# A two-layer graph network: per-node work of the first layer moved from two stages of its own into the first gather loop

## The chip, the cores and the metric

One NeuronCore of a Trainium2 chip runs the whole program, written by hand in Bass: five engines (TensorE, VectorE, ScalarE, GpSimd, SyncE) that run their own instruction lists and meet only at semaphores. In the rows they are PE (PEld for its weight loads), DVE, ACT, POOL and SP. The metric is the device time of one launch in microseconds, lower is better. All data is float32.

## The reference

A graph of 12,500 nodes with 256 features and 200,000 edges; the edges are sorted by `dst`, and `dst` is 12500·u² for uniform u, so low nodes have many edges and high ones few.

```python
h = relu(layernorm(x))                      # h0
mean = segment_sum(h[src], dst) / max(deg, 1)
x = x + h @ W_self.T + b_self + mean @ W_neigh.T        # x1
h = relu(layernorm(x))                      # hin
# two graph attention layers on h; the first begins with the projection z = h @ W0,
#   el = sum(z * al0), er = sum(z * ar0)
# attention logits leaky_relu(el[src] + er[dst]), softmax over the edges of a dst, sum of z[src] * alpha,
# residual, bias, elu; then the same with W1, al1, ar1, b1
out = x + h_after_two_layers
```

## The kernel before

Nodes are cut into 98 tiles of 128 (`NT`), edges into 98 chunks of 2048 (`NCH`), a chunk into 4 quads of 512, a quad into 4 tiles of 128 edges.

**Preparation** (lines 273 to 497). Edge lists are loaded, turned and written as tables. The last block of it makes `src_tab` (per chunk 128 x 16 source indices), `negrel` (the one-hot's offsets, kept in SBUF for all chunks) and `side` (two 0/1 columns per quad: a quad's sums fall into two neighbouring node tiles, `base` and `base + 1`). `rounds_i` is the largest number of tiles that any quad spans beyond those, plus one; every loop over the chunks is run that many times. A `nc.Block()` ends when all its engines have ended.

**h0 stage** (lines 523 to 605): layer norm and relu of x, stored to `h0_tab`.

**Gather loop** (`aggregate`, lines 610 to 1268, three times: "sage" on `h0_tab`, then "gat0" and "gat1" on `z_tab`). Each chunk's rows come by 16 indirect DMAs (line 747), issued by POOL, each for 128 rows, into one of three slots (`SLOTS`). POOL may refill a quad of a slot when TensorE has summed the quad that lay there three chunks earlier (`sums`). ACT makes one-hot matrices two chunks ahead (lines 778, 781); TensorE waits for all rows of a chunk and multiplies quad after quad (line 890: 4 matmuls of 128 x 128 by 128 x 257, two instructions each); DVE adds the result to `acc`, which holds all 98 tiles in SBUF, once for each of the two tiles (line 1050). The sage loop has a passenger: tile n's self term `x + b_self + h0 @ W_self.T`, done in chunk n (lines 668 to 692, 895 to 913, 1068 to 1078) and stored to `x1_tab`. SP loads indices three chunks ahead and the self rows. The order on each engine is the order in which `chunk` of that engine calls its steps. The gat loops have other passengers (attention weights).

**Two node stages behind the sage loop.** First (lines 1276 to 1431): for each tile the mean (line 1329), two transposes (1376), copy (1411), product with `W_neigh` (1386), the sum with `x1_tab`'s rows (1335), statistics (1337, 1343), rows stored back; then rstd of all tiles. Second (`node_stage("norm", ...)`, lines 1433 to 1746): rows of `x1_tab` loaded again, relu (1536) to `hin_tab`, two transposes (1710), copy (1465), product with `W0` and the attention vectors (1721), copies (1559, 1642, 1643) and a store to `z_tab`; POOL clears `acc` meanwhile (1740). Loads and stores are halves of 7 tiles.

**Semaphores of a stage** are kept in a list that only grows, and SP clears all of that list after each gather loop and each node stage (`clear_stage_sems`, line 105): 22 after the sage loop, 45 after the norm stage, 86 from the end of gat0 on.

```python
for q in range(QUADS):
    if not peeled:
        pool.wait_ge(s["sums"], g.q + QUADS * c - QUADS * SLOTS + q + 1)
    for t in range(q * QT, q * QT + QT):
        pool.indirect_dma_start(slots[:, k, t, 0:width], None, table, ...)
```

Of the kernel before, what the change touches and what calls it, by code (L numbers as in the profile page):

```python
# [35 lines left out]
NPAD = NT * P  # L36
LAST_ROWS = NODES - (NT - 1) * P
# [23 lines left out]
PAD_NODE = NPAD - 1  # L61

# [21 lines left out]
def gnn_kernel(nc, x, src, dst, w_neigh, w_self, b_self,  # L84
               w0, al0, ar0, b0, w1, al1, ar1, b1, out):
    ctx = ExitStack()
    with ctx:
# [29 lines left out]
        z_tab = dram("z_tab", (NPAD, ROW))  # L117
        x1_tab = dram("x1_tab", (NPAD, D))
        hin_tab = dram("hin_tab", (NPAD, D))
        src_tab = dram("src_tab", (NCH + 1, P, CT), I32)  # L120
# [9 lines left out]
        negrel = sb("negrel", [P, NCH * CT])  # L130
        idx = sb("idx", [P, UNROLL, CT], I32)
        base_row = sb("base_row", [1, (NCH + 1) * QUADS], I32)
        rounds_i = sb("rounds_i", [1, 1], I32)
# [3 lines left out]
        side = sb("side", [P, NCH * QUADS, 2])  # L137
# [9 lines left out]
        er_x = sb("er_x", [P, CT * (ROWS + 1)])  # L147
        er_raw = sb("er_raw", [P, QUADS, 2 * HEADS])
# [31 lines left out]
        mv = sb("mv", [P, NT, 2])  # L180
        stats = sb("stats", [P, GROUP, 6])
        mvg = sb("mvg", [P, GROUP, 2])
        rstd = sb("rstd", [P, NT])
        nbias = sb("nbias", [P, NT])
        deg_inv = sb("deg_inv", [P, NT])
# [86 lines left out]
        lane_ci = in_b[:, 1, 1, 0:1].bitcast(I32)  # L272
        with nc.Block() as block:
            @block.gpsimd
            def _(pool):
# [4 lines left out]
                pool.memset(eps_c[:, :], LN_EPS)  # L280
                pool.iota(lane_ci, [[1, 1]], base=0, channel_multiplier=1).then_inc(s_masks, 1)
# [154 lines left out]
        src_stage = flat[:, 4 * H:4 * H + (NCH + 1) * CT].bitcast(I32)  # L436
        with nc.Block() as block:
            @block.sync
            def _(sp):
                pv = pen_f[:, 0:CE].rearrange("c (t p) -> c t p", p=P)  # L440
                n = 0
                for h in range(HEADS):
                    sp.dma_start(pen_rows[:, h, :, 0:P], pv).then_inc(s_estore, 16)
                    with nc.allow_non_contiguous_dma(reason="a column per tile, once"):
                        for col in (P, P + 1):
# [14 lines left out]
                sp.dma_start(src_tab.rearrange("c p t -> p c t"),  # L460
                             src_stage.rearrange("p (c t) -> p c t", t=CT)).then_inc(s_src, 16)
# [15 lines left out]
            def _(dve):  # L477
                V = nc.vector
                V.memset(src_stage[:, NCH * CT:], 0).then_inc(s_sT, 1)
                for j in range(2 * CT):  # L480
                    dve.wait_ge(s_eT, j + 1)
                    to, done = ((src_stage, s_sT), (negrel[:, :], s_dT))[j % 2]
                    V.tensor_copy(to.rearrange("p (c t) -> p c t", t=CT)[:, 0:NCH, j // 2],
                                  pair[j % 2][:, 0, 0:NCH]).then_inc(done, 1)
# [4 lines left out]
                V.tensor_scalar(rounds_i[:, :], old[0:1, 0:1], 1.0, None, ALU.add)  # L489
# [6 lines left out]
                V.tensor_scalar(side[:, :, 0], turn_bf, lane_col[:, 0:1], None, ALU.is_le)  # L496
                V.tensor_scalar(side[:, :, 1], turn_bf, lane_col[:, 0:1], None, ALU.is_gt)
# [25 lines left out]
        with nc.Block() as block:  # L523
            @block.gpsimd
            def _(pool):

                pool.memset(in_a[:, :, :, :], 0.0).then_inc(s_xz, 1)

                pool.memset(accf, 0.0)

            @block.sync
            def _(sp):
# [23 lines left out]
                sp.wait_ge(s_src, 16)  # L556
# [51 lines left out]
        rounds = nc.values_load(rounds_i[0:1, 0:1], min_val=1, max_val=NT)  # L608

        def aggregate(name, table, gat):  # L610
# [11 lines left out]
            sm("idx", UNROLL)  # L622
# [10 lines left out]
            else:  # L633
                sm("self_in", SLOTS)
                sm("self_stored", SLOTS)
                for n in ("self_tr", "self_cp", "self_mm", "self_bias", "self_sum"):
                    sm(n)

            with nc.Block() as block:
                @block.vector  # L640
                def _(dve):
                    if not gat:
                        nc.vector.memset(slots[:, :, :, D:D + 1], 1.0)
                    else:
                        nc.vector.memset(er_x[:, :], 0.0)
# [20 lines left out]
            with nc.Fori(0, rounds) as rnd:  # L666
                with nc.Block() as block:

                    @block.sync
                    def _(sp):  # L670
# [20 lines left out]
                        def index_load(n, b):  # L691
                            sp.dma_start(idx[:, b, :], src_tab[bass.ds(n, 1), :, :]
                                         .rearrange("c p t -> (c p) t")).then_inc(s["idx"][b], 16)

                        def load(g, c, peeled, last=False, ahead=True):
                            n = g.n + c
                            k = slot(c)
                            if not peeled:

                                sp.wait_ge(s["sums"], g.q + QUADS * c - QUADS * SLOTS + 1)  # L700
                            if ahead:
                                index_load(n + SLOTS, (c + SLOTS) % UNROLL)
# [9 lines left out]

                        for b in range(SLOTS):
                            index_load(b, b)
                        for c in range(UNROLL):
                            load(z, c, c < SLOTS)
                        with loop(sp, 1, ITER) as i:
                            g = at(sp, i)
                            for c in range(UNROLL):
                                load(g, c, False)  # L720
                        for c in range(TAIL):
                            load(at(sp, ITER), c, False, last=(c + 1 == TAIL), ahead=False)
                        if not gat:
                            for n in range(NCH - SLOTS, NCH):
                                self_store(at(sp, n // UNROLL), n % UNROLL)
                            for k in range(SLOTS):
# [5 lines left out]
                    def _(pool):  # L732
                        z = at(pool, 0)

                        def gather(g, c, peeled):
                            n = g.n + c
                            k = slot(c)
                            pool.wait_ge(s["idx"][c], 16 * g.i + 16)
                            pool.sem_inc(pool_turn, 1)
                            for q in range(QUADS):  # L740
# [5 lines left out]
                                for t in range(q * QT, q * QT + QT):  # L746
                                    pool.indirect_dma_start(  # L747
                                        slots[:, k, t, 0:width], None, table,
                                        bass.IndirectOffsetOnAxis(ap=idx[:, c, t:t + 1], axis=0),
# [14 lines left out]
                    def _(act):  # L764
                        z = at(act, 0)

                        def one_hot(g, c, q, nth=None):
# [3 lines left out]
                            if nth is None or nth * QUADS + q >= SB:  # L771

                                act.wait_ge(s["sums"], g.q + QUADS * c + q - SB + 1)
                                if gat:
                                    act.wait_ge(s["hot_t"], g.q + QUADS * c + q - SB + 1)
                            for t in range(QT):
                                col = QT * (g.q + QUADS * c + q) + t
                                nc.scalar.activation(onehot[:, b, t, :], lanes[:, :], ACT.Abs,  # L778
                                                     bias=negrel[:, bass.ds(col, 1)]).then_inc(s["wz0"], 1)
# [38 lines left out]
                        def chunk(g, c, ga=None, nth=None, left=2):  # L818
# [8 lines left out]
                            if not gat:  # L827
                                self_copy(g.n + c, nth == 0)
# [966 lines left out]
```

## Time and profile before

| | |
|---|---|
| median of 3 runs | 7032.04 us (7031.12 to 7034.42) |
| the profiled execution | 7018.55 us, its span 7016.8 us |
| busy in the span | PE 68%, DVE 52%, ACT 47%, POOL 66% |
| granted TensorE clock, mean | 0.855 |
| HBM traffic | 744.39 MB read, 107.61 MB written |

The span runs from the first to the last instruction; 1.75 us of the profiled execution's time lie around it. Busy times are of one execution. A row of the timeline merges equal neighbours on an engine: start, length, engine, line, operation, output and inputs, count, and in brackets the idle time before it and what ended it. Stage bounds used below: 258.0 us is the first indirect DMA of the sage loop, 2541.8 us the first of gat0.

### The profile page before, as it was taken

The numbers are of one execution on the slowest core, as the hardware profiler recorded it, in microseconds if no ns is written. First come the engines' busy times: TensorE is split into PE (matmuls) and PEld (weight loads), VectorE is DVE, ScalarE is ACT, GpSimd is POOL, SyncE is SP. The second block draws the span as 40 slices with busy tenths as digits, with TensorE's granted clock in tenths as the row PEclk, the third lists the DMA queues.
The fourth block names the chain that finished last, engine by engine and source line by source line (L and its number), as shares of the span: only waits on it lengthen the run. The fifth ranks groups of instructions, "written<-read, shape, count | busy, mean of one in ns | idle before, by whom it ended". The sixth has DMA issues, their size and how long they took to land. (4 is left out here: it accounts for less than half of the span.)

```text
span 7016.8 us, 107321 instructions
## 1 busy us (share of the span) xinstructions
PE 4783.9 (68%) x23193; PEld 3606.1 (51%) x23193; DVE 3648.7 (52%) x10817; ACT 3298.1 (47%) x8846; POOL 4665.8 (66%) x4762
## 2 busy tenths in 40 slices
PE   1255555555555778888888888676888888888860
PEld 0144444444444556666666666544666666666640
DVE  2212221222123646666666666585666666666668
ACT  0434443344342355555555555344555555555534
POOL 1477777777775137777777777525777777777754
PEclk9977777777777989999999999887999999999985
DMA  5544444444444664444444444343444444444436
GB/s 87 168 125 125 125 124 125 125 125 124 125 125 113 203 191 111 110 110 110 110 109 110 110 110 110 88 162 114 111 111 111 111 110 111 111 110 111 111 99 190
DMA packets 529837, 854.64 MB, mean 122 GB/s; under 512 B 157941, under 2 KB 378869, under 8 KB 529399
## 3 DMA queue, kind: packets, MB, share of 16 engines
q0 software_dynamic: 225792, 629.71, 33.1%
q1 hardware_dynamic: 303801, 222.66, 10.9%
q14 instruction: 210, 1.72, 0.1%
q8 instruction: 34, 0.56, 0.0%
HBM read 744.39 MB, written 107.61 MB: 121 GB/s over the span
## 5 line engine op out<-in xcount | busy, mean ns | idle before, releaser
L747 POOL DMA_INDIRECT slots<-z_tab,idx x3136 | 2977.3, 949 | 962.8 <-issue 945.8
L890 PE MATMUL pair<-slots,onehot 128*128 128x260 f32 (+1 forms) x9408 | 2758.6, 441 | 1125.4 <-DMA slots<-h_tab,idx 1046.5
L890 PEld LDWEIGHTS pair<-slots,onehot 128*128 128x128 f32 x9408 | 1925.5, 216 | 1548.9 <-issue 1250.1
L778 ACT ACTIVATE onehot<-lanes,negrel 128x128 f32<-128x128 f32 x4704 | 1497.6, 389 | 2383.7 <-PE pair L890 2371.9
L1050 DVE SCALAR_TENSOR_TENSOR acc<-pair,side,acc 128x260 f32 (+1 forms) x2352 | 1033.5, 480 | 1643.0 <-PE pair L890 1578.4
L747 POOL DMA_INDIRECT slots<-h_tab,idx x1568 | 1485.3, 947 | 480.3 <-issue 470.9
L1161 DVE TENSOR_TENSOR slots<-slots,ps_w 128x1040 f32<-128x1040 f32 x784 | 941.4, 1222 | 143.3 <-PE ps_w L963 140.1
L781 ACT ACTIVATE onehot<-onehot,one_c 128x512 f32<-128x512 f32 x1176 | 848.5, 722 | 38.1
L936 PE MATMUL ps_x<-w_self_neigh,er_x 128*64 128x128 f32 x6272 | 836.2, 283 | 11.0 <-ACT w_self_neigh L790 11.0
L936 PEld LDWEIGHTS ps_x<-w_self_neigh,er_x 128*64 128x64 f32 x6272 | 691.8, 140 | 121.7 <-issue 75.1
L1092 DVE COPY soft<-slots 128x64 f32<-128x64 f32 x196 | 42.6, 217 | 910.8 <-DMA slots<-z_tab,idx 907.6
L923 PE MATMUL pair<-ident,onehot 128*128 128x128 f32 x1568 | 270.4, 298 | 65.9 <-ACT onehot L781 62.5
L1689 POOL TENSOR_TENSOR slots<-slots,bias 128x1792 f32<-128x1792 f32 x28 | 141.5, 5057 | 249.8 <-DMA slots<-hin_tab 249.8
L790 ACT ACTIVATE w_self_neigh<-pair 128x512 f32<-128x512 f32 x392 | 228.6, 583 | 147.3 <-PE pair L923 147.2
L923 PE MATMUL ps_d<-ident,onehot 128*128 128x128 f32 x1568 | 272.2, 302 | 16.0 <-ACT onehot L781 2.8
L943 PE MATMUL ps_c<-ident,soft 128*64 128x128 f32 x196 | 55.7, 284 | 318.4 <-DVE soft L1092 309.5
L790 ACT ACTIVATE w_self_neigh<-ps_d 128x512 f32<-128x512 f32 x392 | 230.3, 588 | 72.6 <-PE ps_d L923 72.6
L923 PEld LDWEIGHTS ps_d<-ident,onehot 128*128 128x128 f32 x1568 | 209.5, 158 | 95.5 <-issue 74.4
L923 PEld LDWEIGHTS pair<-ident,onehot 128*128 128x128 f32 x1568 | 175.9, 148 | 101.8 <-issue 85.0
L943 PEld LDWEIGHTS ps_c<-ident,soft 128*64 128x64 f32 x196 | 21.9, 112 | 387.2 <-issue 386.8
L805 ACT ACTIVATE soft<-ps_x 64x128 f32<-64x128 f32 x196 | 53.3, 272 | 249.8 <-PE ps_x L936 249.8
L949 PE MATMUL ps_c<-ends,head_mask 64*4 64x32 f32 x392 | 45.7, 200 | 176.6 <-DVE ends L1107 176.6
(180 smaller groups left out, 4173.9 us busy)
## 6 DMA issues: line engine op xcount, KB each, us to landing
slots<-z_tab,idx POOLq DMA_INDIRECT x3136
slots<-x_tab SPq DMA_DIRECT2D x42, 896.0 KB, 6.3
z_tab<-slots SPq DMA_DIRECT2D x28, 924.0 KB, 4.5
slots<-h_tab,idx POOLq DMA_INDIRECT x1568
hin_tab<-slots SPq DMA_DIRECT2D x28, 896.0 KB, 6.8
slots<-hin_tab SPq DMA_DIRECT2D x28, 896.0 KB, 5.2
h_tab<-slots SPq DMA_DIRECT2D x14, 896.0 KB, 4.9
soft<-h_tab SPq DMA_DIRECT2D x98, 128.0 KB, 3.0
```

The costliest lines, as they stand in the source:

```text
L747: pool.indirect_dma_start(slots[:, k, t, 0:width], None, table, bass.IndirectOffsetOnAxis(ap=idx[:, c, t:t + 1], axis=0),).then_inc(s["row ...
L778: nc.scalar.activation(onehot[:, b, t, :], lanes[:, :], ACT.Abs, bias=negrel[:, bass.ds(col, 1)]).then_inc(s["wz0"], 1)
L781: nc.scalar.activation(onehot[:, b, :, :], onehot[:, b, :, :], ACT.Relu, bias=one_c[:, 0:1], scale=-1.0).then_inc(s["onehot"], 1)
L790: nc.scalar.activation(hotT[:, q % 2, :], turned[q % 2], ACT.Copy).then_inc(s["hot_c"], 1)
L805: nc.scalar.activation(er_sb[:, :], er_at, ACT.Copy).then_inc(s["er_copied"], 1)
L890: last = T.matmul(banks[(QUADS * c + q) % BANKS][:, 0:cols_in], onehot[:, b, t, :], slots[:, k, q * QT + t, 0:cols_in], start=(t == 0), st ...
L923: last = T.transpose(turned[q % 2][:, t * P:t * P + P], onehot[:, hot_buf(c, q), t, :], ident[:, :])
L936: last = T.matmul(er_at, er_x[:, i * ROWS:(i + 1) * ROWS], hotT[:, q % 2, t * P:t * P + P], start=(i == 0), stop=(i == CT - 1))
L943: T.transpose(el_at, el_cols[:, :], ident[:, :]).then_inc(s["el_rows"], 1)
L1050: V.scalar_tensor_tensor(out=to, in0=banks[(QUADS * c + q) % BANKS][:, 0:cols_in], scalar=side[:, bass.ds(g.q + QUADS * c + q, 1), w], in1 ...
L1161: V.tensor_tensor(v, v, w.unsqueeze(3).broadcast_to([P, QT, HEADS, HD + 1]), ALU.mult).then_inc(s["scaled"], 1)
L1689: pool.tensor_tensor(v, v, bias[2 if final else layer][:, :].unsqueeze(1) .broadcast_to([P, HALF, D]), ALU.add).then_inc(s["bias"], 1)
```

## The change

The mean, norm and first projection of a node tile are done in the sage loop's chunks as soon as the tile has all its edges, and the two node stages go. Each chunk has two places for tiles (`PAIRS = 2`); a place without a finished tile works on one of two spare tiles (numbers 98 and 99; the tables get 256 rows more for them, zeroed once). `slot_row` says which tile each place takes. It is worked out by DVE in the preparation: before chunk c, tiles below `base_row` of the chunk's first quad are done, at most c - 1, and at most two are taken per chunk. The first 96 tiles (`DONE`) go this way if `rounds_i` is 1 and the count reaches 96 (`keep`); otherwise the sage loop runs one round more, in which every place of the rounds before is spare. Tiles 96 and 97 are done in a block behind the loop. Chunk constants (`src_tab`, `negrel`, `side`) become one record of 40 numbers per partition and chunk, loaded into a ring of six; so ACT's first one-hot of a chunk waits for the record, and SP waits for `added` of a whole chunk where it waited for the first quad's `sums`.

```diff
-        src_tab = dram("src_tab", (NCH + 1, P, CT), I32)
+        rec_tab = dram("rec_tab", (NCH + 1, P, REC), I32)
...
+                sp.wait_ge(s_dT, CT)
+                sp.wait_ge(s_side, 2)
+                sp.dma_start(rec_tab.rearrange("c p w -> c p w"), rec_stage_i).then_inc(s_src, 16)
...
+                then(V.tensor_copy(cap, cap_i))
+                then(V.tensor_copy(ready, base_row[:, 0:NCH * QUADS:QUADS]))
+                then(V.tensor_scalar(cap, cap, 0.0, None, ALU.max))
+                then(V.tensor_tensor(ready, ready, cap, ALU.min))
+                then(V.tensor_tensor_scan(upto[0][:, 1:], twos, ready, 0.0, ALU.add, ALU.min))
+                then(V.tensor_tensor_scan(upto[1][:, 1:], twos, cap, 0.0, ALU.add, ALU.min))
...
+                for m in range(PAIRS):
+                    for i in range(2):
...
+                        then(V.tensor_tensor(room, upto[i][:, 1:], upto[i][:, 0:NCH], ALU.subtract))
...
+                sp.wait_ge(s_xz, 2)
+                for tab in (x1_tab, hin_tab):
+                    sp.dma_start(tab[NPAD:NTAB, :].rearrange("(t p) d -> p t d", p=P),
+                                 accf[:, 0:2 * D].rearrange("p (t d) -> p t d", t=2)).then_inc(s_src, 16)
+                sp.wait_ge(s_src, 48)
...
+            def means(dve, n, tiles, first=False):
...
+                    V.tensor_scalar(node_deg[:, m:m + 1], acc_cols(tiles[m], D, 1), 1.0, None, ALU.max)
+                V.reciprocal(node_deg[:, :], node_deg[:, :]).then_inc(s["node_inv"], 1)
+                    V.tensor_scalar(node_mean[:, m, :], acc_cols(tiles[m], 0, D), node_deg[:, m:m + 1], None, ALU.mult)
+                    V.tensor_copy(acc_cols(tiles[m], 0, AW), zero_c[:, 0:1].broadcast_to([P, AW]))
...
                             if not peeled:
-                                sp.wait_ge(s["sums"], g.q + QUADS * c - QUADS * SLOTS + 1)
+                                sp.wait_ge(s["added"], 2 * (g.q + QUADS * (c - SLOTS + 1)))
...
+                        def node_moves(n, first=False, last=False):
...
+                                z_store(sp, n - 1, tiles[0:PAIRS])
+                            x1_h_store(sp, n, tiles[0:PAIRS])
+                            sp.wait_ge(s["node_xout"], 16 * PAIRS * n + 16 * PAIRS)
+                            if not last:
+                                x1_load(sp, tiles[PAIRS:])
```

The order of one chunk n on each engine afterwards (new steps marked +; n-1 is the chunk before):

```
TensorE  quad 0, + 4 transposes of relu rows (n-1), self transposes, quad 1, + 8 products z (n-1), quad 2,
         + 4 transposes of means (n), self products, quad 3, + 8 products W_neigh (n)
VectorE  + means and zeroing of acc (n), adds 0 and 1, + z tails (n-1), self bias, adds 2, self sum, adds 3,
         + x1 sum, statistics, rstd (n)
ScalarE  one-hot 0, + copy (n-1), self copy, one-hot 1, + 2 z copies (n-1), one-hot 2, + copy (n), one-hot 3,
         + sqrt, 2 relus (n)
SyncE    (for n-3) record and self loads as before, + 2 z stores, 4 stores of x1 and hin, a wait for x1, 2 loads of x1
```

A product is two instructions, as in the quads. Behind the loop a block does the same steps once for tiles 96 and 97, and all semaphores are cleared again. The list gets 23 names more.

## Rows read from the trace of the kernel before

**Rows 1.** Busy time by stretch: sage loop, between the loops, gat0; clock, DMA share, GB/s last.
```profile
258.00:2220.00 1962.00, 1013.55 (x3686) 820.89 (x3686) 405.05 (x970) 791.51 (x2052) 1484.68 (x1568) 0.76 0.43 125
2220.00:2541.80 321.80, 246.11 (x1214) 188.43 (x1214) 184.27 (x714) 125.09 (x302) 23.12 (x6) 0.92 0.63 203
2541.80:4600.00 2058.20, 1697.80 (x8912) 1255.18 (x8912) 1343.11 (x4022) 1087.99 (x2987) 1504.62 (x1575) 0.91 0.41 108
```

**Rows 2.** Line 747's instructions: ns min/median/max, first and last start in us.
```profile
L747 POOL DMA_INDIRECT slots<-z_tab,idx x3136: 942/946/1196, 2541.8 to 6774.2; - x196
L747 POOL DMA_INDIRECT slots<-h_tab,idx x1568: 942/946/1211, 258.0 to 2219.6; - x196
```

**Rows 3.** Timeline, TensorE in one chunk of the sage loop.
```profile
1501.67 3.51 PE L890 MATMUL pair<-slots,onehot 128*128 128x257 f32 x8 [8.83 <-DMA slots<-h_tab,idx]
...
1505.02 0.38 PE L902 MATMUL ps_x<-ident,soft 128*128 128x128 f32 x2
...
1505.23 3.63 PE L890 MATMUL pair<-slots,onehot 128*128 128x257 f32 x16
...
1508.70 1.03 PE L911 MATMUL ps_w<-w_self_neigh,soft 128*128 128x256 f32 x4
```

**Rows 4.** Timeline, GpSimd and VectorE in a chunk of gat0.
```profile
3526.12 0.94 POOL L747 DMA_INDIRECT slots<-z_tab,idx  x1 [0.30 <-issue]
3526.40 0.22 DVE L1092 COPY soft<-slots 128x64 f32<-128x64 f32 x1 [5.93 <-DMA slots<-z_tab,idx]
...
3527.36 0.95 POOL L747 DMA_INDIRECT slots<-z_tab,idx  x1 [0.31 <-issue]
```

**Rows 5.** Groups between the loops: busy us, mean ns of one, idle before.
```profile
L1536 ACT ACTIVATE slots<-slots,nbias,rstd 128x256 f32<-128x256 f32 x98 | 57.7, 592 | 22.0 <-DMA slots<-x_tab 10.5 <-issue 5.8 <-DMA hin_tab<-slots 5.6
...
L1337 DVE BATCH_NORM_STATS2 stats<-slots 128x6 f32<-128x256 f32 x98 | 41.9, 427 | 3.4
L1465 DVE COPY onehot<-pair 128x256 f32<-128x256 f32 x98 | 41.6, 425 | 62.2 <-PE pair L1710 62.1
...
L1329 DVE TENSOR_SCALAR onehot<-acc,deg_inv 128x256 f32 x70 | 23.6, 337 | 4.7 <-DVE mv L1345 3.0 <-DMA slots<-x_tab 1.8
...
L1642 DVE COPY slots<-ps_d 128x4 f32<-128x4 f32 x49 | 7.5, 154 | 7.0 <-ACT slots L1559 5.9 <-PE ps_d L1721 0.8
...
L1429 DVE SCALAR_TENSOR_TENSOR nbias<-mv,rstd 128x98 f32<-128x98 f32 x1 | 0.3, 260 | 0.0
```

**Rows 6.** DMA issues: count, KB each, median us from issue to landing.
```profile
soft<-h_tab SPq DMA_DIRECT2D x98, 128.0 KB, 3.0
x_tab<-soft SPq DMA_DIRECT2D x98, 128.0 KB, 1.9
```

**Rows 7.** Timeline, end of the preparation.
```profile
130.91 0.42 DVE L497 TENSOR_SCALAR side<-slots,lane_col 128x392 f32<-128x392 f32 x1
131.60 3.08 POOL L527 MEMSET slots<- 128x3584 f32 x1 [129.07 <-POOLq L437]
```

**Rows 8.** Timeline from the last chunk's rows to the first gather of gat0.
```profile
2225.35 3.47 PE L890 MATMUL pair<-slots,onehot 128*128 128x257 f32 x8 [11.97 <-issue]
...
2235.25 0.88 DVE L1050 SCALAR_TENSOR_TENSOR acc<-pair,side,acc 128x257 f32 x2 [1.36 <-PE pair L890]
2236.42 0.12 POOL L1251 MEMSET carry<- 4x36 f32 x1 [15.84 <-POOLq L667]
...
2239.64 0.23 POOL L1261 IOTA slots<- 128x128 int32 x1 [3.11 <-ACTq L1258]
...
2528.12 0.37 SPq L1501 DMA_DIRECT2D z_tab<-slots  x1
...
2541.82 0.97 POOL L747 DMA_INDIRECT slots<-z_tab,idx  x1 [3.80 <-DMA idx<-src_tab]
```

**Rows 9.** Timeline, end of gat1: the same two POOL instructions around the clear.
```profile
6801.58 0.12 POOL L1251 MEMSET carry<- 4x36 f32 x1 [26.46 <-POOLq L667]
6808.78 0.23 POOL L1261 IOTA slots<- 128x128 int32 x1 [7.08 <-ACTq L1258]
```

More of the change, by code:

```diff
@@ new lines, in _, with then @@
+                row = [0]
+                def then(ins):
+                    row[0] += 1
+                    ins.then_inc(s_row, 1)
+                    dve.wait_ge(s_row, row[0])
+                rows = in_a[0:1, 1, 2:6, :].rearrange("p t d -> p (t d)")
+                twos, cap, ready = (rows[:, i * P:i * P + NCH] for i in range(3))
+                upto = [rows[:, (3 + i) * P:(3 + i) * P + NCH + 1] for i in range(2)]
+                room = rows[:, 5 * P:5 * P + NCH]
+                keep = rows[:, 6 * P:6 * P + 4]
@@ L664, in hot_buf, with tile_rows, slot_tiles @@
                 return (QUADS * c + q) % SB
-            with nc.Fori(0, rounds) as rnd:
+            def tile_rows(tab, tile):
+                return tab[bass.ds(tile * P, P), :]
+            def slot_tiles(eng, at_, count):
+                return nc.values_load_multi_w_load_instructions(
+                    slot_row[0:1, bass.ds(at_, count)], [eng.engine], min_val=0, max_val=NT + PAIRS - 1,
+                    skip_runtime_bounds_check_because="written as a tile number, at most a spare one")[1]
@@ new lines, in z_tails @@
+            def z_tails(dve, n, tiles):
+                V = nc.vector
+                dve.wait_ge(s["node_zc"], PAIRS * n + PAIRS)
+                for m in range(PAIRS):
+                    V.tensor_copy(node_z[:, m, AW:ROW], ps_z[m][:, D:D + HEADS]).then_inc(s["node_tail"], 1)
+                    V.tensor_copy(er_nodes[:, bass.ds(tiles[m] * HEADS, HEADS)],
+                                  ps_z[m][:, D + HEADS:D + 2 * HEADS]).then_inc(s["node_tail"], 1)
+            with nc.Fori(0, rounds if gat else sage_rounds) as rnd:
@@ L830, in chunk @@
                                 one_hot(g2, c2, 1, nth2)
+                            if not gat and nth != 0:
+                                z_copies(act, g.n + (c - 1), nth == 1)
+                            if ahead:
                                 if gat:
@@ L866, in _ @@
                             chunk(at(act, ITER), c, left=TAIL - 1 - c)
+                        if not gat:
+                            h_copy(act, NCH - 1)
+                            z_copies(act, NCH - 1)
                     @block.tensor
@@ L1186, in chunk @@
                             base = bases(g, c)
+                            start = first and c == 0
+                            if not gat:
+                                if start:
+                                    tiles = slot_tiles(dve, 0, PAIRS)
+                                else:
+                                    tiles = slot_tiles(dve, PAIRS * (g.n + (c - 1)), 2 * PAIRS)
+                                    dve.wait_ge(s["added"], 2 * (g.q + QUADS * c))
+                                means(dve, n, tiles[-PAIRS:], start)
                             if more:
@@ L1199, in chunk @@
                             if not gat:
+                                if not start:
+                                    z_tails(dve, g.n + (c - 1), tiles[0:PAIRS])
                                 self_bias(g, c, n)
@@ L1255, in aggregate @@
                 clear_stage_sems()
+            ends_at = [DONE + m for m in range(PAIRS)]
             s_back = sem(f"{name}_back")
```

458 lines of the change are left out of this document (281 added, 177 removed).

## The prediction

> **What bounds the kernel now.** I read the table by stretch first, to see which engine paces each stage. In the sage loop [rows 1] every engine but GpSimd is idle half of the time or more: TensorE is busy 1013.55 of 1962.00 us, VectorE 405.05, ScalarE 791.51, and GpSimd's 1484.68 are 1568 indirect DMAs and nothing else. Line 747's own list [rows 2] says the rest: 946 ns each with a minimum of 942, from 258.0 to 2219.6 us, so one issue per (2219.6 - 258.0)/1567 = 1.252 us and a chunk of 16 per 20.03 us. GpSimd issues without a break, and the loop lasts as long as its issues. In one chunk's timeline [rows 3] TensorE waits 8.83 us for rows and then runs: the first quad in 3.51 us, the next two in 3.63 together (1.82 each). The granted clock of the loop is 0.76 [rows 1], a mix of the two levels (1.2 and 2.4 GHz), and the burst starts low and goes high after that first quad. TensorE's burst ends some 10 us after the rows came. As a slot is refilled three chunks after it was filled, the refill waits for a sum made some 35 us before; the issues have that much slack.
>
> Between the last issue, which ends at 2219.6 + 0.95 = 2220.6, and the first gather of gat0 at 2541.82 [rows 8] lie 321.2 us in which GpSimd issues nothing. That stretch is on the path in full: gat0 reads `z_tab`, which its last stage writes.
>
> **The change, part by part.**
>
> *Preparation.* VectorE works out `slot_row` after `side`, whose second half ends at 131.33; the next block starts at 131.60 [rows 7], so VectorE is what this block waits for, and what is added is on the path. It is 33 steps that each wait for the one before: 24 on a row of up to 99 numbers (0.26 by line 1429 [rows 5], whose rows are as long), two scans (taken at twice that), seven on single numbers (0.154 by line 1642 [rows 5], the smallest copy there): 24 x 0.26 + 2 x 0.52 + 7 x 0.154 = 8.4; with the waits I take 9.5. Behind the h0 stage SP zeroes the spare rows by two DMAs of 256 KB and waits for them: two issues of 0.37 and a landing between those of 128 KB, 1.9 and 3.0 [rows 6], 3.2 us. One memset more and one register load: 1 (estimate). Sum **+14**, bounds 9 to 22. The store of records is 2 MB where it was 0.8, but lies under the h0 stage: 0.
>
> *The sage loop.* Per chunk TensorE gets 8 transposes (4 pairs of 0.38) and four groups of four product instructions (1.03 each) [rows 3]: 1.5 + 4.1 on 1013.55/98 = 10.3, so **16.0 of 20.03 us**. VectorE gets two means (0.337), two zeroings and an x1 sum of 512 (four times 0.425, line 1465 as nearest), two statistics (0.427) and eleven small steps (0.154) [rows 5]: 4.9 on 4.1, 9.0 us. ScalarE gets two copies, two z copies, a root and two relus, seven at no more than 0.592 [rows 5]: 4.1 on 8.1, 12.2 us. None reaches 20.03. The steps are chained, though: from the rows' arrival TensorE's list ends at 16.0 (each copy that it needs from ScalarE has a quad of 1.82 in front of it), x1 sum, statistics, root and scale take about 2.6, the relus 1.2: near 20. What waits for the relus, the transposes of chunk n-1 behind quad 0 of chunk n, stands 3.5 us after the next arrival, at 23.5. So the chain has 3.5 us to spare, and the issues have their 35 behind that.
>
> SP's queue gets 8 DMAs and three waits per chunk. Loads of chunk n, the index record of n+3 and the self rows now stand behind the last add of chunk n-3 (some 15 us after its rows' arrival where it was 4) and are needed two chunks later. Behind them SP waits for the relus and for the x1 store (1.9), then loads x1 for the next chunk, which lands (3.0) about 26 us after the arrival, 6 us into the next chunk; the x1 sum needs it at 16. In the gat loops the same later wait delays the tables of weights, wanted a chunk later. All of this I cost at 0; with the cover gone a late load costs up to 3.0 a chunk. The traffic grows by 8 x 128 KB per chunk, 52 GB/s on 125; between the loops 203 GB/s went at a DMA share of 0.63 [rows 1], so gathered rows may land later, but the issues don't wait for that.
>
> Whether GpSimd's issue gets slower beside a busier VectorE the sage loop can't show. gat0 does: VectorE is busy 1343.11 of 2058.20 us there [rows 1], and the median of an issue is 946 ns in both [rows 2]. The bounds are 0 and the time in which VectorE's new steps from SBUF to SBUF run, 2 x 0.337 + 2 x 0.425 = 1.5 us a chunk, 149 in all. The nearest row is a VectorE copy of that kind [rows 4]; it lies wholly inside an issue, which takes 0.94 us, and the next issue starts 1.24 us after it. I take 0. The loop **+0**, bounds 0 and half a microsecond a chunk, 49, for what is left of the two.
>
> *Behind the loop.* Counted from 2220.6. The last rows start TensorE 4.7 us later [rows 8]; the chain to the relus is 20; transposes 0.8, copy 0.6, products 2.1, z copies 0.85, tails 0.6; two z stores 0.7 and landing 1.9: 32.2. From the last add's end, 2236.13, to the next block, 2239.64 [rows 8], is 3.5; VectorE's five further steps for the places add 1.1, the longer list of semaphores 1.4 (below): 38.2. Tiles 96 and 97 with nothing beside them: means, transposes, products 5.4 (4.4 at the high clock, 6.4 at the low), to the relus 3.8, to the z stores' issue 6.7, waits 1: 55. The last z store's issue to the first gather was 2541.82 - 2528.12 = 13.7 [rows 8], with the landing of a half group of tiles; two tiles land some 2.6 sooner: 11. So 321 become 66, **-255**, bounds 55 and 90 for the 66.
>
> *Later stages.* A clear of 22 names stands between two GpSimd steps 3.22 us apart [rows 8], one of 86 names between the same steps 7.20 apart [rows 9]: 0.062 a name. 23 names more, in three later clears: 3 x 1.4 = **+4**.
>
> Sum: 14 + 0 - 255 + 4 = -237. Against the profiled execution: 7018.55 - 237 = 6782. The runs shown are 13 us above that execution in the median, so I forecast 7032 - 237 = **6795 us**.
>
> **The rivals.**
>
> *The chain of a chunk becomes the bound.* Copies that come late, semaphore latencies that I left out, or x1 landing late stretch the chain by some 4.5 us, to 21 us a chunk: 98 x 1 = +96, **6891**. For it: about forty waits are added per chunk and the spare is 3.5 us. Against: TensorE's list is 16.0, and bursts that follow each other sooner start at the high clock, as gat0 shows with 0.91 at 82% busy [rows 1]. Chance 0.09.
>
> *GpSimd is held off by VectorE.* Each mean and each zeroing of `acc` stops the issue while it runs: 98 x 1.5 = 149, **6944**. For it: no step of that kind and size runs beside GpSimd now. Against: a shorter one costs nothing [rows 4]. Chance 0.05.
> The Trainium skill states such a rule in SBUF — State Buffer, Who interferes with whom: a copy or tensor_scalar from SBUF to SBUF in a two-port mode and GpSimd lock each other out of a shared port for a whole instruction, and descriptors for GpSimd's DMAs are then not written. By that rule the time would be this rival's, 6944; the trace does not agree [rows 4]: neither the 0.22 us copy nor the 0.94 us issue was lengthened.
>
> *Slower than before: TensorE at the low clock throughout.* If the added small products, with gaps between them, kept the clock low, the quads would take 4 x 3.51 = 14.0 and the rest, 7.0 at the high level, 3.51/1.82 = 1.93 times that, 13.6: 27.6 us a chunk, (27.6 - 20.03) x 98 = +742, **7537**. It decides from 20.03 + 237/98 = 22.4 us a chunk. Against: today's bursts, half as long, reach the high level after one quad [rows 3]. Chance 0.03.
>
> *It does not do what it says.* If 96 tiles are not reached, a second pass over all chunks follows: 98 x 20.03 = 1963 more, **8758**. With dst = 12500·u², the first edge of chunk 97 is rank 198,656 of 200,000: node 12,333, tile 96.3, and the chunks before it finish at most 1.99 tiles each, under two. That one pass suffices today 1568 = 98 x 16 issues show [rows 2]. Chance 0.02.
>
> **How the numbers follow.** The forecast has 0.81. Its bounds: -266 + 9 + 4 = -253, 6779, and -231 + 22 + 6 + 49 = -154, 6878; rounded outward a little, 6772 to 6880, which leaves out most of the first rival and all the others. A measurement here tells about 0.2% (14 us) from no change. Faster by more: 0.81 + 0.09 + 0.05, less 0.01 for what may shrink them, 0.94; slower: 0.03 + 0.02; within: 0.01.
>
> **What would show it.** Line 747's first group should again be 1568 issues at 946 ns and 1962 us long, starting near 272; first gather of gat0 about 66 us behind the last issue; TensorE 16 us busy a chunk with a granted clock above 0.76. Wrong if TensorE's idle time in the loop is no longer ended by gathered rows, if GpSimd's idle between issues is ended by line 890, if an issue's mean is over 0.98 us, or if there are 3136 issues of the first kind.

## The result and the profile after

| | before | after | ratio |
|---|---|---|---|
| median, 4 runs each | 7031.58 us | 6803.41 us | 0.9675 [0.9663, 0.9687] |
| the profiled execution | 7018.55 us | 6798.54 us | |

The forecast was 6795 us and the range 6772 to 6880. In one and the same kernel the median gather issue is 946 ns in some executions and 949 in others, which over 4704 issues is 14 us; the first profile of after (949) and that of before (946) are not alike in this, so where a few us matter, a second profile of after, at 946 ns, is used.

Busy time by stretch of the kernel after (columns as in [rows 1]): the sage loop, between the loops, gat0.

```profile
260.20:2226.80 1966.60, 1447.32 (x6002) 1193.32 (x6002) 816.82 (x2707) 1085.65 (x2729) 1488.85 (x1567) 0.85 0.60 177
2227.80:2294.60 66.80, 29.90 (x98) 22.29 (x98) 15.76 (x62) 10.33 (x26) 0.77 (x5) 0.60 0.20 53
2294.60:4360.00 2065.40, 1699.24 (x8909) 1259.13 (x8910) 1340.77 (x4021) 1088.27 (x2986) 1511.81 (x1575) 0.90 0.40 109
```

Against [rows 1] the sage loop has TensorE at 1447 where it was 1014 us, VectorE at 817 where it was 405, ScalarE at 1086 where it was 792, and its length is still that of GpSimd's issues. The 322 us behind it are 67. The granted clock of the loop rose from 0.76 to 0.85.

Line 992's issues (747 in [rows 2]), the sage loop of the first profile, then sage, gat0 and gat1 of the second:

```profile
L992 POOL DMA_INDIRECT slots<-h_tab,rec x1568: 942/949/1191, 260.2 to 2226.8; - x196
...
L992 POOL DMA_INDIRECT slots<-h_tab,rec x1568: 942/946/1171, 259.9 to 2222.9; - x196
L992 POOL DMA_INDIRECT slots<-z_tab,rec x1568: 942/946/1192, 2290.2 to 4257.3; - x196
L992 POOL DMA_INDIRECT slots<-z_tab,rec x1568: 942/946/1192, 4566.1 to 6534.5; - x196
```

With these and the same row of before (gat0 there 2541.8 to 4507.6, gat1 4810.0 to 6774.2) the 230.3 us between the spans of the two executions at 946 ns (7016.8 and 6786.5) are split: start +1.9, sage loop +1.4, behind it 322.2 to 67.3 = -254.9, gat0 +1.3, between gat0 and gat1 302.4 to 308.8 = +6.4, gat1 +4.2, from the last issue to the end 242.6 to 252.0 = +9.4.

One chunk's timeline of after, TensorE and the steps around it:

```profile
1507.67 3.44 PE L1150 MATMUL pair<-slots,onehot 128*128 128x257 f32 x8 [5.91 <-DMA slots<-h_tab,rec]
...
1510.94 0.60 PE L828 MATMUL pair<-ident,er_x 128*128 128x128 f32 x4
...
1513.71 1.16 PE L837 MATMUL ps_c<-wz,node_lhs 128*128 128x264 f32 x4 [0.21 <-ACT node_lhs L793]
...
1520.37 1.89 PE L819 MATMUL ps_d<-w_self_neigh,node_lhs 128*128 128x256 f32 x8
...
1522.40 0.69 DVE L866 TENSOR_TENSOR node_in<-node_in,ps_d 128x512 f32<-128x512 f32 x1 [0.75 <-PE ps_d L819]
...
1525.11 1.09 ACT L787 ACTIVATE er_x<-node_in,node_nbias,node_rstd 128x256 f32<-128x256 f32 x2 [0.51 <-DVE node_nbias L877]
```

TensorE still waits for rows, 5.91 us where it was 8.83 [rows 3]. From the rows' arrival (1507.67) to the end of the relus (1526.20) are 18.5 us; their transposes (line 828) are due behind quad 0 of the next chunk, near 1531.

### The profile page after: what moved, and what is told of

Read it like the earlier page. It is cut to its first block and busy times, and to the rows that moved or that the text cites. A ratio compares the mean times of both kernels' runs of the same rounds, so it can differ in the third digit from the quotient of the medians.

```text
span 6796.7 us, 109120 instructions
## 1 busy us (share of the span) xinstructions
PE 5006.4 (74%) x24393; PEld 3820.7 (56%) x24393; DVE 3893.4 (57%) x11944; ACT 3479.8 (51%) x9244; POOL 4661.8 (69%) x4763
## 5 line engine op out<-in xcount | busy, mean ns | idle before, releaser
L992 POOL DMA_INDIRECT slots<-z_tab,rec x3136 | 2989.6, 953 | 963.3 <-issue 947.8
L1025 ACT ACTIVATE onehot<-lanes,rec 128x128 f32<-128x128 f32 x4704 | 1499.0, 389 | 1870.3 <-PE pair L1150 1857.3
L992 POOL DMA_INDIRECT slots<-h_tab,rec x1568 | 1489.8, 950 | 481.6 <-issue 470.5
L1323 DVE SCALAR_TENSOR_TENSOR acc<-pair,rec,acc 128x260 f32 (+1 forms) x2352 | 1032.5, 479 | 722.8 <-PE pair L1150 677.6
L819 PE MATMUL ps_d<-w_self_neigh,node_lhs 128*128 128x256 f32 x792 | 189.1, 382 | 0.7 <-ACT node_lhs L774 0.7
```

Of the source, the lines that this page charges most:

```text
L819: last = nc.tensor.matmul(ps_d[:, m * D:m * D + D], node_lhs[:, (2 * m + i) * P:(2 * m + i) * P + P], wnT[:, i, :], start=(i == 0), stop=( ...
L1323: V.scalar_tensor_tensor(out=to, in0=banks[(QUADS * c + q) % BANKS][:, 0:cols_in], scalar=rec_f[:, c, 2 * CT + 2 * q + w:2 * CT + 2 * q + ...
```

## The experiments

"The changed kernel" without more is its second profile, taken on one chip with three of the kernels below: 6787.55 us, ratio 0.9672 [0.9659, 0.9685].

**The changed kernel again.** No edit.

> The changed kernel itself, beside the kernels below. If the 3 ns an issue (949 against 946 in the median, 18 us over the three loops) belong to the execution that was profiled, the median issue is 946 ns here and the three loops are 4 to 7 us shorter each than in its first profile, the kernel about 230 us shorter than before. If they belong to the change, the median issue is 949 ns again and the ratio 0.9675 as measured first.

The median issue was 946 ns, the loops 3.6, 4.8 and 2.7 us shorter than in the first profile, and the ratio the same. So the 3 ns are no part of the change. The last run of this study showed it from the other side: an edit that doesn't touch the loops had a median of 949 again.

**The record alone.**

```diff
-        idx = sb("idx", [P, UNROLL, CT], I32)
-        negrel = sb("negrel", [P, NCH * CT])
-        side = sb("side", [P, NCH * QUADS, 2])
+        rec = sb("rec", [P, UNROLL, REC], I32)
...
-                sp.wait_ge(s["sums"], g.q + QUADS * c - QUADS * SLOTS + 1)
+                sp.wait_ge(s["added"], 2 * (g.q + QUADS * (c - SLOTS + 1)))
```

> The kernel of before with the records alone: one 40-word record a chunk in place of the index load and the two resident tiles of constants, and none of the node work moved. Theory A (the 3 ns that each gather's issue became longer in the changed kernel come with the record, whose index column has a stride of 160 bytes): about 18 us longer than before over the three loops, 7049 us, issue means of 949 to 953 ns. Theory B (the 3 ns are not the record's): 7031 us within 4, issue means of 946 to 949 ns. Under both the stretch behind the first loop stays at 321 us: none of the gain is the record's.

7028.84 against 7017.60 us, ratio 1.0016 [1.0006, 1.0026], median issue 946 ns, loops of 1961.7, 1964.6 and 1965.7 us. So the record brings nothing and costs the loops nothing; theory B holds for them. Against the first profile of before, this one is longer elsewhere: 4.5 us from the cast of `turn_tab`'s rows to the first statistics of x (below), 7.5 between the sage loop and gat0 (329.7 us, not the 321 expected), 3 behind gat1. Why stages that it doesn't touch took longer stays open.

**Indices from a tile of their own.**

```diff
+        idx = sb("idx", [P, UNROLL, CT], I32)
...
+                            sp.dma_start(idx[:, b, :], rec_tab[bass.ds(n, 1), :, 0:CT]
+                                         .rearrange("c p w -> (c p) w")).then_inc(s["rec"][b], 16)
...
-                                        bass.IndirectOffsetOnAxis(ap=rec[:, c, t:t + 1], axis=0),
+                                        bass.IndirectOffsetOnAxis(ap=idx[:, c, t:t + 1], axis=0),
```

> The changed kernel with the gather's indices read from a compact tile of their own, which a second small load a chunk fills. Theory A (the record's stride or offset lengthens each issue by 3 ns): about 18 us shorter than the changed kernel, 6785 us, issue means back at 946 to 949 ns in all three loops. Theory B (something else, or variation from one execution to another): 6803 us within 4, issue means of 949 to 953 ns.

6787.41 us, ratio 0.9668 [0.9652, 0.9684], median 946 ns. Taken alone that looks like theory A; beside the changed kernel's 6787.55 us at 946 ns it is no difference, and A falls.

**Eight more copies per chunk on VectorE**, from the second chunk on, into a tile that nothing reads.

```diff
+                for m in range(8):
+                    dve.wait_ge(s["node_spare"], 8 * (n - 1) + m)
+                    V.tensor_copy(spare[:, :], zero_c[:, 0:1].broadcast_to([P, AW])).then_inc(s["node_spare"], 1)
```

> The changed kernel with eight more zero copies of 260 columns a chunk on VectorE, SBUF to SBUF, right behind the two that clear the accumulators. They take 0.25 to 0.32 us each, 2.0 to 2.6 us a chunk, where VectorE has 3 to 4 us of waiting for the first sums. Theory (the loop is as long as GpSimd's issues, and VectorE's copies don't hold GpSimd off): 6803 us within 8, loop 1966 us, issue mean about 950 ns. Rival (GpSimd is held off while VectorE copies from SBUF to SBUF): 196 to 255 us longer, 6999 to 7058 us, the issue mean or the idle time between issues grown by 0.12 to 0.16 us an issue.

6794.78 us, ratio 0.9681 [0.9665, 0.9697], median issue 946 ns (the run with the index tile, on the same chip, took 6787.41). The loop is 1972.6 us long, 9.6 more than the changed kernel's 1963.0, and GpSimd's busy time 1495.17 us, 9.5 more than 1485.67: all of it lies inside the issues. Timeline, GpSimd and VectorE:

```profile
1509.51 0.94 POOL L997 DMA_INDIRECT slots<-h_tab,rec  x1 [0.30 <-issue]
...
1510.76 1.00 POOL L997 DMA_INDIRECT slots<-h_tab,rec  x1 [0.30 <-issue]
1510.86 2.67 DVE L863 COPY spare<-zero_c 128x260 f32<-128x260 f32 x8
1512.06 0.96 POOL L997 DMA_INDIRECT slots<-h_tab,rec  x1 [0.31 <-issue]
1513.33 1.01 POOL L997 DMA_INDIRECT slots<-h_tab,rec  x1 [0.30 <-issue]
```

An issue beside the copies takes 0.02 to 0.07 us longer; 2.67 us of copies cost a chunk 9.6/98 = 0.10 us. The rival, that they cost their own length, falls.

**The mean products four and ten times.**

```diff
-                for m in range(PAIRS):
+                for m in range(4 * PAIRS):
+                    m %= PAIRS
                     for i in range(2):
                         last = nc.tensor.matmul(ps_d[:, m * D:m * D + D],
```

(10 in place of 4 in the longer one, which ran first.)

> The changed kernel with the four mean products of a chunk done ten times instead of once: 9 times about 0.95 us of TensorE, +8.5 us a chunk. Theory (a chunk's work may grow until the round trip from one chunk's second transposes to the next one's, 14.8 of 20.07 us, fills a chunk's issues): 14.8 + 8.5 = 23.3 us a chunk, 3.2 x 98 = +316 us, about 7120 us, TensorE waiting for nothing that a gather brings; less if the granted clock rises with the work. Rival 1 (the whole chain from a chunk's rows to its relus, 18.5 us, must fit a chunk): 27 us a chunk, +680 us, about 7480 us. Rival 2 (the loop is bound by the issues whatever the node work): 6803 us.

> The changed kernel with the four mean products of a chunk done four times instead of once: 3 rounds of 1.68 us more (a round is eight passes; ten rounds in the run before took 16.8 us), +5.0 us a chunk. Theory (what must fit into a chunk's 20.07 us is the round trip over the second transposes, 14.8 us): 14.8 + 5.0 = 19.8 us, still covered: within 10 us of the changed kernel. Rival 1 (the chain from a chunk's rows to its relus, 18.5 us, must fit): 23.5 us a chunk, +340 us. Rival 2 (any TensorE work added costs its length): +494 us.

Ten times: 7850.73 us, in one execution. Four times: 6803.38 us, ratio 0.9697 [0.9682, 0.9712]. Issues and what GpSimd waited for in the run with ten, TensorE's second transposes (of the relu rows, line 829 here) of two chunks with the ten rounds between them, then the sage loop by engine and the same transposes with four:

```profile
L993 POOL DMA_INDIRECT slots<-h_tab,rec x1568: 940/946/1212, 260.4 to 3191.7; - x196
...
its engine sat idle before it (us, times) until:
  PE pair L1151: 981.1, 121
```
```profile
1514.11 0.66 PE L829 MATMUL pair<-ident,er_x 128*128 128x128 f32 x4 [2.27 <-ACT er_x L787]
...
1523.17 17.43 PE L820 MATMUL ps_d<-w_self_neigh,node_lhs 128*128 128x256 f32 x80
...
1544.60 0.66 PE L829 MATMUL pair<-ident,er_x 128*128 128x128 f32 x4 [2.27 <-ACT er_x L787]
```
```profile
260.00:2230.70 1970.70, 1756.28 (x8318) 1475.87 (x8319) 815.89 (x2700) 1077.30 (x2728) 1493.39 (x1567) 1.00 0.60 176
```
```profile
1512.81 0.66 PE L829 MATMUL pair<-ident,er_x 128*128 128x128 f32 x4 [1.27 <-ACT er_x L787]
...
1532.94 0.66 PE L829 MATMUL pair<-ident,er_x 128*128 128x128 f32 x4 [1.20 <-ACT er_x L787]
```

Both expectations mis-sized the edit. The x8 of the chunk's timeline is one round of products, not two, and the second expectation's 1.68 us a round was read off a row that shows 77 of the 80 instructions of ten rounds. Ten rounds take 17.43 us and one 1.89, so a round more is (17.43 - 1.89)/9 = 1.73 us, nine are 15.5 and three 5.2.

With ten, the second transposes of two chunks are 30.49 us apart (32.0 in one chunk of six, where they themselves take 1.11 us in place of 0.66), and 30.49 - 15.54 = 14.95: the round trip over the second transposes, as the theory had it (14.8). Rival 1 would make it 18.5 + 15.5 = 34.0. It is not TensorE's own work that fills the chunk either, as TensorE still waits 2.27 us of each for the relus. GpSimd now waits for TensorE's sums. So 20.04 - 14.95 = 5.1 us a chunk are spare (20.04 is 16 issues of the changed kernel's second profile).

Three rounds are 5.2 and just fill that: 14.95 + 5.18 = 20.13 us, and the second transposes of that run are 20.13 us apart. The loop grew by 7.7 us, which is 0.08 a chunk, not by 340 or 494. Those 7.7 lie in the issues (1493.39 against 1485.67 us); GpSimd waited for the sums once, for 0.3 us, so how the issues came to keep TensorE's pace is open. In all, this kernel is 15.8 us longer than the changed one, where at most 10 were expected: another 9 lie behind the loop, 76.5 where 67.3 were, where the block for tiles 96 and 97 does the same products with no cover.

**Short clears**: each clear gets the names that its own stage used.

```diff
-                    for handle in shared.values():
-                        sp.sem_clear(handle)
+                    for n in names:
+                        sp.sem_clear(shared[n])
```

> The changed kernel with each clear going over the semaphores that its own stage used, not over all that any stage has named so far: 22 names fewer behind the two last tiles, 39 behind the second loop, 90 behind the middle stage, 62 behind the third loop, 90 behind the last. Theory (the clears are serial and grow with the list): 303 names at 0.062 us, -19 us, at most 0.11 us each, -33 us; the clear at the end of the third loop 12.6 us down to about 6. Rival (the growth of the late stages is variation from one execution to another): 0, and the late stages as long as in the changed kernel beside it.

6768.49 us, ratio 0.9647 [0.9634, 0.966], 19.1 us shorter than the changed kernel beside it. Timeline around the clear at the end of gat1, as in [rows 9], the changed kernel and then this one:

```profile
6559.09 0.12 POOL L1550 MEMSET carry<- 4x36 f32 x1 [23.65 <-ACTq L1524]
6571.96 0.23 POOL L1561 IOTA slots<- 128x128 int32 x1 [12.75 <-ACTq L1558]
```
```profile
6550.23 0.12 POOL L1552 MEMSET carry<- 4x36 f32 x1 [23.58 <-ACTq L1526]
6557.30 0.23 POOL L1563 IOTA slots<- 128x128 int32 x1 [6.95 <-ACTq L1560]
```

12.87 us for 109 names, 7.07 for 52. (The count in the expectation is a little high: 22, 34, 86, 57 and 86 names fewer are 285, so 0.067 us each on average.) There is no fixed price per name: the same 52 take 4.92 us behind gat0 and 7.07 behind gat1, and before took 7.20 there for 86.

The late stages are now 300.5 us (4257.2 to 4557.7) and 240.9 (6525.7 to 6766.6), where the changed kernel has 308.8 and 252.0 and before had 302.4 and 242.6. What grew in them, in us (a clear: between the two GpSimd steps around it, or from a stage's last store to the next memset or the end; own steps: from the IOTA behind the clear to the stage's last store):

| | before | changed kernel | short clears |
|---|---|---|---|
| four clears: behind gat0, the node stage, gat1, the last stage | 6.69, 9.80, 7.20, 9.79 | 7.23, 12.03, 12.87, 10.98 | 4.92, 6.62, 7.07, 5.77 |
| own steps of the two node stages | 239.5, 198.2 | 245.2, 203.6 | 244.7, 203.5 |

So of the 15.8 us by which the late stages grew, 9.6 are clears, and the short clears take back more than that, 18.7. The own steps grew by 11.0, which the short clears left as they were, and the rest shrank by 4.9. The kernel with the record alone has 242.4 and 202.0 for the own steps, though nothing in them was changed; why they vary is open.

**Two edits for the start**, with the short clears: the 33 steps of the list go from the end of the preparation to VectorE's start of the h0 stage (with their scratch rows in `er_x`), and the zeroing of the spare rows goes ahead of the last two stores.

```diff
+                then(V.tensor_copy(cap, cap_i))
...
                 half_stats(0, 0)
...
+                sp.wait_ge(s_xz, 2)
+                for tab in (x1_tab, hin_tab):
...
                 store(NG - 1, 0)
                 store(NG - 1, 1)
                 sp.wait_ge(s_h0[0], 16 * NG)
                 sp.wait_ge(s_h0[1], 16 * NG)
-                sp.wait_ge(s_xz, 2)
-                for tab in (x1_tab, hin_tab):
```

> The changed kernel with three edits: the short clears; the 33 short VectorE steps that make the list of finished tiles moved from the end of the preparation to the start of the first node stage, where VectorE waits some 8.5 us for the first rows of x; the zeroing of the spare rows issued before the last two stores of that stage. Theory: -8 for the list, -4 for the zeroing, -19 for the clears: 31 us shorter than the changed kernel, the first gather at 248 us in place of 260. Rival (what bounds the preparation's end is the transfer on SyncE's queue, not VectorE's steps, and the stores hide the zeroing): the first gather at 258 to 260, -19 us from the clears alone.

6783.72 us, ratio 0.9666 [0.9652, 0.9679]: 15 us longer than with the short clears alone, the first gather at 274.6 us. The timeline shows a cause that neither theory had:

```profile
126.36 3.08 POOL L550 MEMSET slots<- 128x3584 f32 x1 [123.67 <-POOLq L458]
...
126.54 2.96 DVE L622 CAST er_x<-er_x 1x98 f32<-1x98 int32 x1
...
129.38 21.83 POOL L552 MEMSET acc<- 128x26000 f32 x1
...
129.53 21.73 DVE L623 CAST er_x<-base_row 1x98 f32<-1x98 int32 x1
151.30 0.20 DVE L624 TENSOR_SCALAR er_x<-er_x 1x98 f32<-1x98 f32 x1
```

A VectorE cast of 98 numbers in one partition ended 0.05 us after GpSimd's memset that began 0.15 us before it; one line earlier the same with the shorter memset.

**The same with the memset held back** until all 33 steps are done, and, as another kernel, short clears and early zeroing with the list left where it was.

```diff
+                pool.wait_ge(s_row, 33)
                 pool.memset(accf, 0.0).then_inc(s_xz, 1)
```

> The three edits of the run before, and GpSimd's memset of the accumulators (21.8 us) held back until VectorE's list of finished tiles is written; nothing else is changed. Theory (there, VectorE's second step of the list, a 98-element copy from SBUF to SBUF in one partition, stood for 21.7 us because the memset held the port that both use; not because of its place in the stage): the copy takes 0.2 us, the list is done by 138 us, the first gather starts at 251 to 255 us in place of 274.6, and with the short clears the kernel is 22 to 31 us shorter than the changed kernel, ratio to before about 0.9635. Rival (the list is slow there for another reason, such as the loads of x that run beside it): the copy is slow again, the first gather at about 270 us or later, ratio 0.9666.

> The changed kernel with the short clears and the early zeroing of the spare rows, the list left where the change put it. Theory: -19 for the clears and -3 to -4 for the zeroing, the first gather at 256 us in place of 260, ratio to before about 0.9642. Rival (the last stores of the stage wait behind the zeroing on the same queue and the end comes no earlier): the first gather at 260 us, ratio 0.9647 as with the short clears alone.

6772.80 us, ratio 0.9641 [0.9628, 0.9655], and 6772.05 us, 0.9642 [0.9629, 0.9656]. With the memset behind the list the cast takes 0.23 us (timeline, the two steps and the first statistics of x):

```profile
135.05 0.23 DVE L624 CAST er_x<-base_row 1x98 f32<-1x98 int32 x1
...
143.06 21.77 POOL L553 MEMSET acc<- 128x26000 f32 x1 [8.10 <-DVE slot_row L645]
148.36 2.38 DVE L594 BATCH_NORM_STATS2 stats<-slots 128x6 f32<-128x256 f32 x7 [5.36 <-DMA slots<-in_x]
```

So the memset was what held it. But the first gather is at 263.6 us, and with the list in its old place at 263.7: moving the list gained nothing, and both expectations missed the clock time. What comes before the cast of `turn_tab`'s rows differs by some 6 us between executions of kernels that are alike there (it starts at 124.3 in the changed kernel, at 129.8 and 130.1 in these two), so the start is counted from that cast:

| | cast to first statistics of x | cast to first gather |
|---|---|---|
| before | 13.9 | 127.8 |
| record alone | 18.4 | 132.2 |
| changed kernel | 18.4 | 135.6 |
| list in its place, early zeroing | 18.4 | 133.6 |
| list under the loads, early zeroing | 18.6 | 133.8 |

18.4 with the list there, 18.6 with it moved, 18.4 with no list (the record alone): it is not the list that the first statistics wait for. What the four with 18.4 to 18.6 share is the store of the records, issued 1.25 us behind the cast, with the loads of x behind it; in the kernel before, a smaller store is issued with the cast. DMA issues of the kernel before and of the changed kernel (SPq is SyncE's queue; KB, median us from issue to landing):

```profile
src_tab<-slots SPq DMA_DIRECT2D x1, 792.0 KB, 11.0
```
```profile
rec_tab<-slots SPq DMA_DIRECT2D x1, 1980.0 KB, 14.8
```

3.8 us more to land and 1.25 later in the issue are, within some half a microsecond, the 4.5 by which the statistics come later. The next two runs move the store. Early zeroing gains 2.0.

**The store behind the loads**, with the list moved and with the list in place; short clears and early zeroing stay in both.

```diff
                 load(0, 0)
                 load(0, 1)
+                sp.dma_start(rec_tab.rearrange("c p w -> c p w"), rec_stage_i).then_inc(s_src, 16)
```

> The run with the list under the first load and the memset behind it, and the record's store (1980 KB) issued behind the first two loads of x instead of ahead of them. Theory (from the store's issue to the first statistics of x it is 17.1 to 17.3 us wherever the list stands, because the loads of x stand behind the store in the queues; the list alone is hidden by it): with the store behind the loads, the first statistics come about 11.5 us after the copy of turn_tab where they came 18.6 us after it: 5 to 7 us sooner, of which the store takes back some in the loop of the stage; the first gather 2 to 7 us sooner, counted from that copy, than in the run before. Rival (the loads of x take that long after the memset by themselves): no sooner.

> The run with the short clears and the early zeroing, list in its old place, and the record's store issued behind the first two loads of x. Theory: now the list's 8.3 us set when the stage begins and the loads take 5.5 us from their issue, so the first statistics come 18 us after the copy of turn_tab, as before: 0 to 1 us gained there; taken with the run beside it, neither edit gains alone, both together do. Rival (the store alone holds the loads, the list nothing): 5 to 7 us sooner here too.

6778.58 us, ratio 0.9641 [0.9628, 0.9654], and 6786.76, 0.9653 [0.9639, 0.9666]. Timeline with both moved: cast, first loads, store, first statistics.

```profile
124.20 0.36 DVE L511 CAST slots<-slots 128x392 f32<-128x392 int32 x1 [28.69 <-DMA slots<-turn_tab]
...
128.76 1.01 SPq L529 DMA_DIRECT2D slots<-in_x  x2
...
129.82 0.56 SPq L564 DMA_DIRECT2D rec_tab<-slots  x1
...
136.81 2.38 DVE L591 BATCH_NORM_STATS2 stats<-slots 128x6 f32<-128x256 f32 x7
```

From the cast 12.6 us to the first statistics and 131.1 to the first gather with both moved; 18.3 and 139.5 with the store alone moved. As the theory had it for the first statistics: store and list cover each other, and only both together free them. What it had not: with the store alone moved, the next loads of x are late (the third statistics come at 164.22 us after 13.27 of waiting), and the first gather comes 5.9 us later than with nothing moved.

**A version that beats both kernels** is the one with the short clears: 0.9647 to before, against 0.9672 for the changed kernel. The ratios with the further edits, 0.9641 and 0.9642, lie inside its interval; their gain is read from the profiles' start alone.

## Why the prediction was right

*What bounds the loop.* Right. The sage loop lasts as long as 1568 issues, 1963.0 us against 1961.6, with all the node work in it. Busy per chunk: TensorE 14.8 us (16.0 forecast), VectorE 8.3 (9.0), ScalarE 11.1 (12.2). The traffic is 177 GB/s, the 125 and 52 of the forecast. One reading was a little off: TensorE was not idle half of the time before, 1013.55 of 1962.00 us are 52% busy.

*The chain.* Right in kind: what has to fit is the way to the relus' transposes behind quad 0 of the next chunk. 20 us were forecast with 3.5 to spare, 18.5 and 5.1 measured. The rival that it becomes the bound was a question of about 5 us: at 5.2 more per chunk the loop was 0.08 us a chunk longer, at 15.5 it was lost.

*Behind the loop.* Right: -254.9 for -255, 66.4 us from the last issue's end to the first gather of gat0 for 66 forecast. The forecast's fear of the low clock for the last two tiles came true (line 819's products, x8, take 3.78 us there and 1.89 in the loop), and its value between the two levels was nearly enough: from that block's first step to the issue of the z stores are 17.3 us for 16.9, and to the first gather of gat0 another 9.5 for 11.

*Preparation.* This step failed in its reason and its size. "VectorE is what this block waits for, and what is added is on the path" is true of the block's end (the memset that opens the next block, at 131.60 in [rows 7], comes 9.9 us behind the cast where it came 1.4) but not of what follows: the first loads of x wait for the store of records. And that store was put at "0", "under the h0 stage". It is 4.5 us, the 33 steps (8.3 us long, 8.4 forecast) are 0, zeroing and the rest are 3 to 4: 8 us for 14. On the clock only 2 showed, as the executions differ by some 6 ahead of that.

*Later stages.* A term mis-sized: +4 forecast, +15.8 measured (6.4 + 9.4). The clears are 9.6 of that. Their price per name came from two clears of different stages (3.22 and 7.20 us) and is not one price: the clear at the end of gat1 takes 12.87 with 109 names in the changed kernel and took 7.20 with 86 before, 0.25 for each of the last 23. The other 6 are the node stages' own steps, 11.0 longer, less 4.9 elsewhere; the forecast had nothing for them, and their cause is open.

The sum, -237, was -230 between executions alike in their issues: the start 12 better than forecast (6 by the step above, 6 by the execution), the late stages 12 worse, and the loops 7 worse together, which were put at 0. That the first two cancel is luck.

*The rivals.* GpSimd held off by VectorE: the loop's VectorE work from SBUF to SBUF, and eight copies more, cost what 0.10 us a chunk shows, not their length. TensorE at the low clock: the clock rose, to 0.85, and to 1.00 in the run with four rounds, where TensorE is busy 1756 of 1971 us. A second pass: there are 1568 issues.

## What to carry to other kernels

Work can be given to a loop that one queue paces, up to the length of the round trip that the loop carries, not of the chain that a timeline shows; adding a known amount until the loop breaks measures what is spare. Before a serial step is costed, ask what the work behind it waits for: here a store in front of the next loads hid it, and moving the one without the other gained nothing or lost. Anything that is walked once per name or per buffer, such as a list of semaphores to clear, belongs to the price of a change that adds names, and a price per name taken from one place need not hold at another.

## What the runs showed of the hardware

GpSimd's memset of 21.83 us held a VectorE cast from SBUF to SBUF for 21.73 us, one of 3.08 us held one for 2.96, and without the memset the cast took 0.23. VectorE's statistics ran beside that memset at their usual 2.38 us for seven. In the other direction VectorE's copies lengthened GpSimd's indirect DMAs by 0.02 to 0.07 us of 0.94. The Trainium skill (SBUF — State Buffer, Who interferes with whom) has a copy or cast in a two-port mode and GpSimd lock each other out of a shared port for a whole instruction. The memset's rows agree, in the direction in which GpSimd came first; the issues beside the copies do not show a lock of a copy's length; in which mode the copies ran, no row says.

The median issue of a gather is 946 or 949 ns from one execution to the next, in one and the same kernel (946 and 949 in the two profiles of the changed kernel).
